# Scan units of one or two chunks, three output banks and VectorE's finish in the last image, taps loaded first, and new orders in a convolution + WKV kernel on eight cores

## The chip, the cores and the metric

The kernel runs on the eight cores of one Trainium2 chip. Each core computes four of the 32 images and exchanges nothing with the others. The time of a run is the device time in microseconds (us) of the slowest core. A core has TensorE (matmuls, shown as PE, its weight loads as PEld), VectorE (DVE), ScalarE (ACT), GpSimd (POOL) and SyncE (SP, which only issues DMAs here). They run at once, each through its own list of instructions in order, and are tied together by semaphores.

## What is computed

The input is x, 32 images of 96 channels by 56 x 56. Two residual blocks follow each other, each on a group normalization (32 groups of 3 channels):

```python
x = x + _L0_conv_ref(_gn(x), w3, w5, w7)          # depthwise 3x3, 5x5, 7x7 on 32 channels each
x = x + _L1_conv_ref(_gn(x), Wk, Wv, Wr, Wo, ln_g, ln_b, w_decay, u)

# _L1_conv_ref, over the T = 3136 pixels of an image in raster order:
k, v, r = xs @ Wk.T, xs @ Wv.T, xs @ Wr.T
x_bi = 0.5 * (wkv(w, u, k, v) + flip(wkv(w, u, flip(k), flip(v))))
h = sigmoid(r) * x_bi
h = (h - mean(h)) * rsqrt(var(h) + 1e-5) * ln_g + ln_b
out = h @ Wo.T
```

Here wkv is y_t = (S_t + e^u e^k_t v_t) / (Z_t + e^u e^k_t), where S and Z are running sums of e^k v and e^k that decay by e^w at each pixel.

## The kernel before, in words

An image is cut into 7 chunks of 448 pixels (CH), that is 8 image rows each. The work of an image goes through these steps, whose names stand in the orders below, as step.image.part.

The convolution: stats1, means1, scale1 (statistics of the first normalization), windows and mask (ScalarE and GpSimd prepare the input windows), high and low (they are split in two f16 parts), convolve.c.0-15 (TensorE, 216 matmuls in 6 pairs of groups), add (VectorE adds the result of a pair to the pixels), stats2, place, parts, aggregate, means2, norms2, scale2, weights2, bias (second normalization, folded into the projection weights wg and kvr_bias). The DMAs to.c.0-11 bring the pixels into ring, with channels on the partitions; SyncE issues the even ones in the first image, ScalarE the odd ones.

The WKV part: keys and values (TensorE), exp (ScalarE), biased and weigh (the product e^k v), then for each direction in turn scan (VectorE, two running sums of one unit, denominators and numerators, into the buffer states), sums (VectorE, adds the pixel's own term to both), invert (ScalarE, Ln and Exp on the denominators), quotient (GpSimd; in the second direction followed by an add to yfirst). A scan unit is one chunk: UNIT = 1, so NU = 7 units for a direction and DIRS = 14 for an image. The buffer states holds BUFS = 6 units, and a scan waits until the quotient of the unit six before it is done.

The output: receptance (TensorE), gate (ScalarE's sigmoid into th, and a product with yfirst by GpSimd), centre, square, variance, deviation (layer norm), scaled (VectorE, into hs), residual and project (TensorE, both into the bank o_ps: residual puts the image's pixels there, project adds the output), finish (ScalarE, adds the bias into res) and store. In the last image join (VectorE) takes the place of GpSimd's add and product, and the layer norm turns through three banks (ln_bank); o_ps is one bank, so a residual waits for the finish before it.

The order of steps on each engine is written out by hand in five strings (SP_ORDER, ACT_ORDER, POOL_ORDER, PE_ORDER, DVE_ORDER). The loads ahead of SP_ORDER are written in the code of SyncE (lines 647 to 659). ScalarE's gate needs another activation table than its Ln and Exp, so gates and logs load a table before and after the seven gates of an image.

## Time and profile before

| | us |
|---|---|
| median of 3 runs | 342.52 (340.78 to 343.11) |
| the profiled run, device time | 341.83 |
| its span on the slowest core, core 6 | 340.0 |
| spans of the eight cores | 332.4 to 340.0 |
| VectorE busy | 287.6 (85%), 442 instructions |
| TensorE busy | 283.1 (83%) |
| ScalarE busy | 216.6 (64%) |
| GpSimd busy | 173.3 (51%) |

The table is from the page of the profiled execution. Busy times of different engines overlap. An engine that is busy for a large part of a stretch while the others wait for it sets the pace there; what an engine waits for is read from the timeline, where each row may end in square brackets with the idle time before it and what ended it.

### The profile page before, as it was taken

To read this page: it belongs to the slowest core of one execution; us is meant where nothing else is said; L and a number is where in the kernel's file an instruction comes from. 1 tells how busy PE (TensorE), PEld (TensorE's weight loads), DVE (VectorE), ACT (ScalarE), POOL (GpSimd) and SP (SyncE) were. 2 spreads that over 40 slices of the span, in tenths; PEclk is the share of its full clock that TensorE was granted. 3 is DMA by queue.
4 is the path that set the end of the run, shared out by engine and by line. 5 is a ranking of instruction groups with operands and counts; after the bars stand their busy time and mean duration, and the time that the engine had idled before them with its cause. 6 is when DMAs were issued, how large, how long until landed. Compare 5 with 4: busy or idle time off the path is not lost. (4 is left out here: it accounts for less than half of the span.)

```text
span 340.0 us, 5044 instructions; the slowest of 8 cores (332.4 to 340.0 us)
## 1 busy us (share of the span) xinstructions
PE 283.1 (83%) x1546; PEld 164.3 (48%) x1546; DVE 287.6 (85%) x442; ACT 216.6 (64%) x404; POOL 173.3 (51%) x193
## 2 busy tenths in 40 slices
PE   0259995999738799999799999998899997929992
PEld 0249992665636554565366644663453332303330
DVE  2796460999999999999999999999947999999841
ACT  1391631586875577795878677578545777855871
POOL 0143630566386939795775786233549572242200
PEclk9999997999956999999999999999656997875997
DMA  7932474406414005203230001045200100000121
GB/s 184 320 109 74 96 104 132 141 3 105 98 31 142 3 8 135 65 21 102 45 68 24 0 22 53 0 81 84 48 21 2 41 20 20 13 8 20 40 64 48
DMA packets 14625, 22.06 MB, mean 65 GB/s; under 512 B 2176, under 2 KB 11264, under 8 KB 14592
## 3 DMA queue, kind: packets, MB, share of 16 engines
q1 hardware_dynamic: 13776, 21.07, 25.1%
q10 hardware_dynamic: 816, 0.60, 1.2%
q8 instruction: 14, 0.23, 0.3%
q14 instruction: 19, 0.16, 0.2%
HBM read 12.04 MB, written 4.82 MB: 50 GB/s over the span
## 5 line engine op out<-in xcount | busy, mean ns | idle before, releaser
L1301 DVE TENSOR_TENSOR_SCAN states<-decay_ps,states,terms 96x448 f32<-96x448 f32 x96 | 104.1, 1125 | 0.6
L975 PE MATMUL conv_ps<-planes,wmat_hi 128*128 128x196 f16 x576 | 82.0, 256 | 8.4 <-ACT wmat_hi L673 6.9
L975 PE MATMUL conv_ps<-planes,wmat_lo 128*128 128x196 f16 x288 | 73.6, 255 | 0.0
L975 PEld LDWEIGHTS conv_ps<-planes,wmat_hi 128*128 128x128 f16 x576 | 54.4, 101 | 26.5 <-issue 17.8
L1311 DVE SCALAR_TENSOR_TENSOR states<-terms,eu,states 96x896 f32<-96x896 f32 x56 | 64.8, 1179 | 0.9
L859 POOL TENSOR_TENSOR states<-states 96x448 f32<-96x448 f32 x28 | 34.9, 1248 | 57.1 <-ACT states L747 57.1
L857 POOL TENSOR_TENSOR yfirst<-states 96x448 f32<-96x448 f32 x28 | 33.9, 1220 | 29.4 <-DVE states L1311 13.2
L981 PE MATMUL v_ps<-ring,wg 96*96 96x448 f32 x80 | 43.8, 631 | 4.2 <-DMA ring<-xpix 4.1
L981 PE MATMUL k_ps<-ring,wg 96*96 96x448 f32 x88 | 44.3, 586 | 2.8 <-DVE wg L1258 1.3
L745 ACT ACTIVATE states<-states 96x448 f32<-96x448 f32 x56 | 31.7, 566 | 17.6 <-DVE states L1311 17.6
L1016 PE MATMUL ln_ps<-th,cst 96*96 96x448 f32 x48 | 26.1, 628 | 11.0 <-DVE th L1322 6.4
L747 ACT ACTIVATE states<-states 96x448 f32<-96x448 f32 x56 | 32.3, 577 | 1.8
L1027 PE MATMUL o_ps<-ring,cst 96*96 96x448 f32 x56 | 28.4, 591 | 1.5 <-ACT res L774 1.5
L838 POOL TENSOR_TENSOR planes<-xwin,planes 128x496 f16<-128x496 f32 (+2 forms) x24 | 26.3, 1096 | 6.4 <-ACT planes L712 6.4
L705 ACT ACTIVATE xwin<-xwin,scales_all 128x248 f32<-128x248 f32 (+2 forms) x48 | 26.2, 574 | 5.1 <-DVE xpix L1198 3.4
L975 PEld LDWEIGHTS conv_ps<-planes,wmat_lo 128*128 128x128 f16 x288 | 28.8, 100 | 0.3
L1198 DVE SCALAR_TENSOR_TENSOR xpix<-conv_ps,conv_scale,xpix 128x392 f32<-128x392 f32 x24 | 14.6, 610 | 16.6 <-PE conv_ps L975 16.6
L1032 PE MATMUL o_ps<-hs,wol 96*96 96x448 f32 x56 | 28.0, 582 | 0.0
L1021 PE MATMUL ln_ps<-sqh,cst 96*96 96x448 f32 x48 | 26.0, 626 | 1.2 <-ACT sqh L752 1.2
L757 ACT ACTIVATE ln_ps<-ln_ps,ln_eps 96x448 f32<-96x448 f32 x24 | 14.3, 595 | 19.9 <-PE ln_ps L1021 19.7
L862 POOL TENSOR_TENSOR yfirst<-yfirst,states 96x448 f32<-96x448 f32 x21 | 25.3, 1207 | 1.6
L868 POOL TENSOR_TENSOR th<-th,yfirst 96x448 f32<-96x448 f32 x21 | 24.6, 1178 | 2.1 <-ACT th L739 1.1
(126 smaller groups left out, 408.8 us busy)
## 6 DMA issues: line engine op xcount, KB each, us to landing
xpix<-in_pix_dram SPq DMA_DIRECT2D x12, 392.0 KB, 5.9
out_dram<-res SPq DMA_DIRECT2D x28, 168.0 KB, 1.9
ring<-xpix SPq DMA_DIRECT2D x42, 98.0 KB
xwin<-in_win_dram SPq DMA_DIRECT2D x4, 496.0 KB, 7.5
xwin<-in_win_dram SPq DMA_DIRECT2D x4, 480.0 KB, 5.7
xwin<-in_win_dram SPq DMA_DIRECT2D x4, 464.0 KB, 8.0
ring<-xpix ACTq DMA_DIRECT2D x6, 98.0 KB
terms<-in_taps_dram SPq DMA_DIRECT2D x1, 576.0 KB, 8.7
```

Source lines behind the costliest of these rows:

```text
L705: act.activation(w, w, ACT.Identity, bias=scales1_all[:, a.half, GROUPS + grp:GROUPS + grp + 1], scale=scales1_all[:, a.half, grp:grp + 1] ...
L745: act.activation(d, d, ACT.Ln).then_inc(s_ln, 1)
L747: act.activation(d, d, ACT.Exp, scale=-1.0).then_inc(s_rec, 1)
L838: pool.tensor_tensor(pair_win(planes[:, 1, :], t), pair_win(xwin, t), pair_win(planes[:, 0, :], t), ALU.subtract).then_inc(s_lo, 1)
L857: pool.tensor_tensor(mine, v, r, ALU.mult).then_inc(s_quot, 1)
L859: pool.tensor_tensor(v, v, r, ALU.mult).then_inc(s_quot, 1)
L975: last = pe.matmul(conv_ps[t % 2][:, side * PLANE:(side + 1) * PLANE], tap, view[:, bh:bh + BI, bw:bw + BJ], start=(at == 0), stop=(at == ...
L981: pe.matmul(ps[0:C, 0:CH], wg[:, b.half, i * C:(i + 1) * C], columns(b, j), start=True, stop=True).then_inc(done, 1)
L1027: pe.matmul(o_ps[0:C, 0:CH], cst[0:C, C_IDENT:C_IDENT + C], block_row(n, chunk_out(n, t)), start=True, stop=False)
L1032: pe.matmul(o_ps[0:C, 0:CH], wol[:, :], hs[:, n.count(NCH, t) % HS, :], start=False, stop=True).then_inc(s_o, 1)
L1301: dve.tensor_tensor_scan(state[:, buf(n, g), skip:size], aw.broadcast_to([C, size - skip]), pixels(term, n, g, 1, skip), first, ALU.mult, ...
L1311: dve.scalar_tensor_tensor(both, pixels(terms, n, g, pair=True), eu[:, 0:1], both, ALU.mult, ALU.add).then_inc(s_sums, 1)
```

## The change

Eight things change.

1. A unit is one or two chunks. Tables give the sizes for each image and direction: (1, 1, 2, 2, 1) and (1, 2, 2, 2) for image 0, (2, 2, 2, 1) and (1, 2, 2, 2) for images 1 and 2, (2, 2, 2, 1) and (1, 2, 2, 1, 1) for image 3. That is 9, 8, 8 and 9 units.
2. states is laid out as two rows of six chunks, so that a unit of two chunks is one range; a scan waits for the last unit that held any of its chunks.
3. In the last image the output turns through three banks (o_ps, k_ps, v_ps).
4. For chunks 4 to 6 of the last image there is no residual matmul, and VectorE does finish: it adds the pixels, the bias and the bank in one instruction.
5. VectorE does the last two quotients of the last image.
6. SyncE asks for the taps and the early constants before the pixels of image 0.
7. exp and biased of an image wait for the sums of the same chunks of the image before, by the new units.
8. All five orders are new.

The core of the diff:

```diff
-UNIT = 1
-NU = (NCH + UNIT - 1) // UNIT
-WC = UNIT * CH
-DIRS = 2 * NU
+FIRST_UNITS = ((1, 1, 2, 2, 1), (2, 2, 2, 1), (2, 2, 2, 1), (2, 2, 2, 1))
+SECOND_UNITS = ((1, 2, 2, 2), (1, 2, 2, 2), (1, 2, 2, 2), (1, 2, 2, 1, 1))
+TAIL_FINISH = 4
...
-        states = sb("states", [C, BUFS, 2, WC], F32)
-        den, num = states[:, :, 0, :], states[:, :, 1, :]
+        states = sb("states", [C, 2, BUFS * CH], F32)
+        den, num = states[:, 0, :], states[:, 1, :]
...
+        def out_bank(n, t):
+
+            return (o_ps, k_ps, v_ps)[t % 3 if n.r == IMAGES - 1 else 0]
...
-            load_pixels(Image(0))
-            sp.dma_start(cst[:, 0:C_EARLY], consts[:, 0:C_EARLY]).then_inc(s_const, 16)
             sp.dma_start(w32, w_taps).then_inc(s_wload, 16)
+            sp.dma_start(cst[:, 0:C_EARLY], consts[:, 0:C_EARLY]).then_inc(s_const, 16)
+            load_pixels(Image(0))
...
             def scan(n, g):
-                wait(dve, s_quot, n.count(DIRS, g + 1 - BUFS))
+                if (owner := last_owner(n, g)) is not None:
+                    m, h = owner
+                    dve.wait_ge(s_quot, done(m, h + 1))
+                    if h >= firsts(m):
+                        dve.wait_ge(s_ysum, done_second(m, h - firsts(m) + 1))
...
             def project_out(n, t):
                 pe.wait_ge(s_scaled, n.count(NCH, t + 1))
-                pe.matmul(o_ps[0:C, 0:CH], wol[:, :], hs[:, n.count(NCH, t) % HS, :],
-                          start=False, stop=True).then_inc(s_o, 1)
+                if in_tail(n, t):
+                    wait(pe, s_fin, n.count(NCH, max(0, t - 2)))
+                pe.matmul(out_bank(n, t)[0:C, 0:CH], wol[:, :], hs[:, n.count(NCH, t) % HS, :],
+                          start=in_tail(n, t), stop=True).then_inc(s_o, 1)
...
+            def quotient(n, g):
...
+                dve.tensor_tensor(v, v, den[:, span(n, g)], ALU.mult).then_inc(s_quot, 1)
...
+            def finish(n, t):
...
+                dve.scalar_tensor_tensor(to, o, wob[:, 0:1], x1, ALU.add, ALU.add).then_inc(s_fin, 1)
...
-    scaled.2.6 scan.3.8-10 sums.3.7-9 scan.3.11 join.3.7 sums.3.10 join.3.8 scan.3.12 sums.3.11 join.3.9-10
+    scaled.2.4 scan.3.4-5 sums.3.3-4 scaled.2.5 scan.3.6 sums.3.5 scan.3.7 scaled.2.6 join.3.4-5 sums.3.6 scan.3.8
+    sums.3.7 scaled.3.0 join.3.6 scaled.3.1 sums.3.8 quotient.3.7 scaled.3.2 join.3.7 quotient.3.8 scaled.3.3
+    join.3.8 scaled.3.4 finish.3.4 scaled.3.5-6 finish.3.5-6
```

The orders decide where the work stands, so three places are shown as the engines' lists have them. The line numbers of before and after differ; a name left of an arrow is what is written.

VectorE where the head ends, before: the biases of image 0 (kvr_bias), then the first add of image 1 (xpix<-conv_ps0) and the first scans.

```order
L1258 TENSOR_SCALAR wg<-wt,rsq2 96x288
L1259 SCALAR_TENSOR_TENSOR norms<-squares2,rsq2 96x16
L1264 COPY kvr_bias<-small_ps 96x3
L1265 TENSOR_REDUCE bnd<-small_ps 96x2
L1268 TENSOR_TENSOR worst<-worst,bnd 96x2
L1198 SCALAR_TENSOR_TENSOR xpix<-conv_ps0,conv_scale,xpix 128x392
L1207 BN_STATS bn2<-xpix 128x6
L1295 MEMSET states 96x2
L1301 SCALAR_TENSOR_TENSOR states<-decay_ps,terms 96x447 x2
```

The same place after:

```order
L1298 TENSOR_SCALAR wg<-wt,rsq2 96x288
L1299 SCALAR_TENSOR_TENSOR norms<-squares2,rsq2 96x16
L1238 SCALAR_TENSOR_TENSOR xpix<-conv_ps0,conv_scale,xpix 128x392
L1304 COPY kvr_bias<-small_ps 96x3
L1305 TENSOR_REDUCE bnd<-small_ps 96x2
L1308 TENSOR_TENSOR worst<-worst,bnd 96x2
L1247 BN_STATS bn2<-xpix 128x6
L1337 MEMSET states 96x2
L1343 SCALAR_TENSOR_TENSOR states<-decay_ps,terms 96x447 x2
```

The add now stands ahead of the copy of the biases; its statistics (bn2) still follow them.

ScalarE at the same time, before: DMAs to ring, windows of image 1 (128x240 are those of the 5x5 kernels, 128x232 those of the 3x3 ones), then scale2.0 (log_var2, rsq2).

```order
L606 DMA ring<-xpix 8x16x196 x2
L705 ACTIVATE xwin<-xwin,scales1_all 128x240
L712 ACTIVATE planes<-xwin 128x496
L705 ACTIVATE xwin<-xwin,scales1_all 128x240
L694 ACTIVATE log_var2<-small_ps,gn_eps 96x1
L695 ACTIVATE log_var2<-squares2,tiny 96x16
L697 ACTIVATE rsq2<-log_var2 96x17
```

The same place after:

```order
L734 ACTIVATE xwin<-xwin,scales1_all 128x240 x3
L793 ACTIVATE ew<-vecs 96x1
L794 ACTIVATE eu<-vecs 96x1
L796 ACTIVATE decay_ps<-ew 96x1
L797 ACTIVATE nw<-ew 96x1
L734 ACTIVATE xwin<-xwin,scales1_all 128x232
L635 DMA ring<-xpix 8x16x196
L741 ACTIVATE planes<-xwin 128x496
L723 ACTIVATE log_var2<-small_ps,gn_eps 96x1
L724 ACTIVATE log_var2<-squares2,tiny 96x16
L726 ACTIVATE rsq2<-log_var2 96x17
```

A window of the 3x3 kernels and the last DMA to ring now stand ahead of scale2.0. On SyncE's list the load of these windows (windows.1.0) stands one DMA to ring further ahead than before.

VectorE in the second direction of the last image, before, from the second unit of that direction on (a unit is two scans; L1301 scan, L1311 sums, L1318 and L1322 join, L1330 scaled):

```order
L1301 SCALAR_TENSOR_TENSOR states<-decay_ps,states,terms 96x448 x6
L1311 SCALAR_TENSOR_TENSOR states<-terms,eu,states 96x896 x3
L1301 SCALAR_TENSOR_TENSOR states<-decay_ps,states,terms 96x448 x2
L1318 TENSOR_TENSOR yfirst<-yfirst,states 96x448
L1322 TENSOR_TENSOR th<-th,yfirst 96x448
L1311 SCALAR_TENSOR_TENSOR states<-terms,eu,states 96x896
L1318 TENSOR_TENSOR yfirst<-yfirst,states 96x448
L1322 TENSOR_TENSOR th<-th,yfirst 96x448
L1301 SCALAR_TENSOR_TENSOR states<-decay_ps,states,terms 96x448 x2
L1311 SCALAR_TENSOR_TENSOR states<-terms,eu,states 96x896
L1318 TENSOR_TENSOR yfirst<-yfirst,states 96x448
```

The corresponding place after (L1343 scan, L1355 sums, L1362 and L1366 join, L1382 scaled):

```order
L1343 SCALAR_TENSOR_TENSOR states<-decay_ps,states,terms 96x896 x2
L1355 SCALAR_TENSOR_TENSOR states<-terms,eu,states 96x2x896
L1343 SCALAR_TENSOR_TENSOR states<-decay_ps,states,terms 96x448 x2
L1382 TENSOR_TENSOR hs<-ln_ps,th 96x448
L1362 TENSOR_TENSOR yfirst<-yfirst,states 96x448
L1366 TENSOR_TENSOR th<-th,yfirst 96x448
L1362 TENSOR_TENSOR yfirst<-yfirst,states 96x896
L1366 TENSOR_TENSOR th<-th,yfirst 96x896
L1355 SCALAR_TENSOR_TENSOR states<-terms,eu,states 96x2x896
L1343 SCALAR_TENSOR_TENSOR states<-decay_ps,states,terms 96x448 x2
L1355 SCALAR_TENSOR_TENSOR states<-terms,eu,states 96x2x448
L1382 TENSOR_TENSOR hs<-ln_ps,th 96x448
```

Before, the scans of four units and three sums stood ahead of the first join and followed each other; now a double unit's scans, its sums, a single unit's scans and a scaled stand ahead of it, and the second join is of two chunks. On ScalarE's list the seven gates of image 3 with their two table loads stood between invert.3.6 and invert.3.7, the last unit of the first direction and the first of the second; now they stand between invert.3.5 and invert.3.6, both of the second.

## Rows read from the trace of the kernel before

**Rows 1.** The page: its first line and VectorE's busy tenths in forty slices.
```profile
span 340.0 us, 5044 instructions; the slowest of 8 cores (332.4 to 340.0 us)
...
DVE  2796460999999999999999999999947999999841
```

**Rows 2.** Busy time by stretch: us, engines' busy us (x instructions), granted TensorE clock, DMA.
```profile
60.00:240.00 180.00, 163.74 (x993) 99.66 (x991) 176.85 (x241) 129.00 (x237) 115.80 (x125) 0.96 0.26 58
240.00:260.00 20.00, 19.35 (x44) 9.37 (x45) 14.35 (x26) 9.49 (x19) 13.10 (x10) 0.51 0.07 20
260.00:320.00 60.00, 50.40 (x102) 17.87 (x101) 57.27 (x65) 42.89 (x76) 24.68 (x20) 0.82 0.07 20
320.00:341.00 21.00, 12.96 (x34) 4.62 (x32) 7.08 (x18) 10.11 (x19) 2.31 (x2) 0.88 0.18 54
```

**Rows 3.** Groups by shape: busy us, mean ns, then idle before and its releaser.
```profile
L1301 DVE TENSOR_TENSOR_SCAN states<-decay_ps,states,terms 96x448 f32<-96x448 f32 x96 | 104.1, 1125 | 0.6
...
L859 POOL TENSOR_TENSOR states<-states 96x448 f32<-96x448 f32 x28 | 34.9, 1248 | 57.1 <-ACT states L747 57.1
...
L747 ACT ACTIVATE states<-states 96x448 f32<-96x448 f32 x56 | 32.3, 577 | 1.8
```

**Rows 4.** Timeline of VectorE: start us, us, instruction; tiny, then a run.
```profile
51.55 0.16 DVE L1264 COPY kvr_bias<-small_ps 96x3 f32<-96x3 f32 x1 [1.37 <-PE small_ps L953]
51.62 0.18 DVE L1265 TENSOR_REDUCE bnd<-small_ps 96x2 f32<-96x32 f32 x1
...
291.04 6.34 DVE L1301 TENSOR_TENSOR_SCAN states<-decay_ps,states,terms 96x448 f32<-96x448 f32 x6
297.30 3.25 DVE L1311 SCALAR_TENSOR_TENSOR states<-terms,eu,states 96x896 f32<-96x896 f32 x3
...
310.98 0.62 DVE L1322 TENSOR_TENSOR th<-th,yfirst 96x448 f32<-96x448 f32 x1
311.52 0.61 DVE L1318 TENSOR_TENSOR yfirst<-yfirst,states 96x448 f32<-96x448 f32 x1
```

**Rows 5.** Timeline of TensorE, pairs of 448 columns at full and at half clock.
```profile
193.48 0.91 PE L1027 MATMUL o_ps<-ring,cst 96*96 96x448 f32 x2
194.23 0.92 PE L1032 MATMUL o_ps<-hs,wol 96*96 96x448 f32 x2
...
249.74 1.70 PE L1021 MATMUL ln_ps<-sqh,cst 96*96 96x448 f32 x2
251.24 1.70 PE L981 MATMUL k_ps<-ring,wg 96*96 96x448 f32 x2
```

**Rows 6.** Timeline of VectorE in the hole of the body.
```profile
249.34 0.72 DVE L1258 TENSOR_SCALAR wg<-wt,rsq 96x288 f32<-96x288 f32 x1 [2.91 <-ACT rsq L697]
```

**Rows 7.** Timelines of TensorE and VectorE at the end of the head.
```profile
55.65 1.36 PE L981 MATMUL v_ps<-ring,wg 96*96 96x448 f32 x2 [4.14 <-DMA ring<-xpix]
...
60.10 0.62 DVE L1198 SCALAR_TENSOR_TENSOR xpix<-conv_ps,conv_scale,xpix 128x392 f32<-128x392 f32 x1 [8.12 <-PE conv_ps L975]
60.83 0.57 DVE L1207 BATCH_NORM_STATS2 bn<-xpix 128x6 f32<-128x392 f32 x1
61.34 1.08 DVE L1301 TENSOR_TENSOR_SCAN states<-decay_ps,terms 96x447 f32<-96x447 f32 x1
```

**Rows 8.** TensorE's first convolution; SyncE's queue; DMA issues of 40:50 (us to landing).
```profile
21.01 0.49 PE L975 MATMUL conv_ps<-planes,wmat_hi 128*128 128x196 f16 x2 [6.93 <-ACT wmat_hi L673]
...
43.11 0.46 SPq L627 DMA_DIRECT2D xwin<-in_win_dram  x1
...
xwin<-in_win_dram SPq DMA_DIRECT2D x1, 464.0 KB, 10.8
```

**Rows 9.** Timelines of the tail: ScalarE, TensorE, VectorE, ScalarE.
```profile
290.28 1.28 ACT L777 ACT_TABLE_LOAD   x1
...
304.69 1.81 PE L1016 MATMUL ln_ps<-th,cst 96*96 96x448 f32 x2 [6.43 <-DVE th L1322]
...
319.04 1.15 DVE L1311 SCALAR_TENSOR_TENSOR states<-terms,eu,states 96x896 f32<-96x896 f32 x1
...
334.04 0.63 ACT L774 ACTIVATE res<-o_ps,wob 96x448 f32<-96x448 f32 x1 [1.90 <-PE o_ps L1032]
```

345 lines of the change are left out of this document (187 added, 158 removed).

## The prediction

> **What bounds the kernel now.** I first read the page's digits for forty slices [rows 1]: VectorE is at 9 from the eighth slice to the thirty-seventh, but for a 4 and a 7 in the thirtieth and thirty-first, so the kernel has a head of about 60 us, a long body in which VectorE is full, and a tail. The table of stretches [rows 2] puts numbers to it. From 60 to 240 us VectorE is busy 176.85 of 180 us. From 240 to 260 it is busy 14.35 of 20, the one hole of the body. From 260 to 320 it is busy 57.27 of 60. In the last 21 us it is busy 7.08. So the idle time of the body is 3.15 + 5.65 + 2.73 = 11.5 us, and the rest of it is VectorE work, every microsecond of which stands on the path. TensorE is second: 163.74 of 180 us in the same body, that is 91%. It has little room, and this is the main doubt below.
>
> The hole is read from the timeline [rows 6]: VectorE waits 2.91 us for rsq of image 3 just after TensorE's clock fell. The granted clock is 0.51 in 240:260 [rows 2], that is the 1.2 GHz level for nearly all of it, and a pair of matmuls of 448 columns that starts 0.75 us after the one before it at full clock starts 1.50 us after it here [rows 5].
>
> **The change, part by part.**
>
> *Scan units.* Before there are 14 units of one chunk for each image, 56 in all. Now there are 9, 8, 8 and 9, that is 34, for the same 56 chunks. So 22 units go, and with each of them two scans, one sums, two passes of ScalarE and one quotient of GpSimd. What a joined instruction saves is its fixed part, which no row shows directly, so I work it out from starts [rows 4]. Six scans in a row take 6.34 us, 1.06 each, three sums 3.25 us, 1.08 each. A plain tensor_tensor of 448 elements starts 0.54 us before its follower, and two tiny ones start 0.07 us apart. So 448 elements cost about 0.54 - 0.07 = 0.47 us once over. A sums goes over 896 elements, 0.94 us, and leaves 0.14 fixed. A scan costs about twice the pass, 0.94, and leaves 0.12. One join saves 2 x 0.12 + 0.14 = 0.38 us, 22 of them 8.4 us. Bounds: nothing, if a scan's excess grows with its length (its 1.06 us is 2.25 passes of 0.47, and I only assumed 2); 0.07 for each of the three, 22 x 0.21 = 4.6 us; and upwards 0.18, the whole duration of the tiny reduction [rows 4], 22 x 0.54 = 11.9 us. I take 8.4, between them, since both remainders come out alike for unlike instructions. A loss I exclude: no element is added.
>
> The Trainium skill, "Vector Engine (DVE) Microarchitecture Reference", section 5.2, puts the fixed part of a built-in operation at about 75 ns once instructions overlap. By it the 66 saved instructions would be worth an estimated 5.0 us in place of 8.4, and the forecast would be 3.4 us later; the starts of the tiny pair agree with it, the scans and sums don't.
>
> ScalarE and GpSimd lose fixed parts too, but their idle time costs nothing: GpSimd is busy 115.80 of 180, ScalarE 129.00 [rows 2]. What a longer unit costs is delay: its two passes on ScalarE go from 0.58 us each to at most 1.16, its quotient from 1.25 to at most 2.5 [rows 3], so a unit comes out at most 2.4 us later. Where several units lie between, this is covered: a unit's place in states is needed again three units on, which is 6 us of VectorE and more. In the tail it is not.
>
> *Head.* The taps are asked for first, the pixels 0.9 us later. This frees VectorE's preparation from its place behind the statistics, but ScalarE must still do its eight activations that spread the taps, two window passes and a high part between its first scales and the first convolution, and the scales now come later with the pixels. The convolution started at 21.01 us, 6.93 us after TensorE was free, behind ScalarE's last spread [rows 8]. I price this at nothing, with 2 us to either side. What does move is the end of the head. VectorE idles 8.12 us until 60.10 for the first add of image 1, because the fourth part of that image's convolution stood behind the first keys and values, and these waited 4.14 us for the transfer to ring [rows 7]. Now it stands before bias.0, so the add and its statistics fall into idle time: 60.10 to 61.3, 1.2 us off the body. The first keys now precede the first values, so exp and the weighing by GpSimd end sooner and the first scan, at 61.34 before [rows 7], may start about 0.9 us earlier. Together 2.1 us.
>
> A new wait stands against it. The DMA to.0.11 and scale2.0 are now queued on ScalarE behind windows.1.8, which needs the 464 KB window load; this took 10.8 us to land [rows 8], and before, asked for at 43.11, landed about 53.9, with nothing of image 0 behind it on ScalarE. It is now asked for some 1.5 us sooner, ahead of to.0.8. As long as it lands by 51 us it costs nothing, since ring is the later one; at 53.9 keys would start near 58.3 in place of 55.65, 2.7 us late.
>
> *Tail.* Before, from the end of the last sums, 319.04 + 1.15 = 320.2, to the end of the last finish, 334.04 + 0.63 = 334.7, there are 14.5 us [rows 9]. Now the last two quotients are VectorE's (0.54 in place of 1.25), chunks 4 to 6 need no residual matmul, and three banks take the wait for finish away. My walk, by the durations of the same operations: ScalarE's passes 1.2 after the last sums, which wait about 0.4 for their turn behind deviation.3.2; quotient 0.6; scaled and join 1.8; centre 0.8; square 0.5; variance 0.8; deviation 1.1; scaled 0.6; project 0.8; finish 0.7 (an add from a convolution bank took 0.62 [rows 7], over 392 elements); with signals and ScalarE's turns between them 1.5: 10.8 us, 3.7 saved. But before that the order has a weak place. The gates of image 3, with two table loads of 1.28 us [rows 9], now stand between invert.3.5 and invert.3.6 in the second direction. VectorE has only one scan and one scaled as cover ahead of join.3.4, which needs a gate, and join.3.5, which needs a double quotient. sums.3.6 and scan.3.8 are queued behind these, and scaled.3.0 and join.3.6 behind a later table load and the double invert.3.6. I count 1.2 us there and 2.4 us at scaled.3.0, 3.6 in all, against 0.7 of waiting before. So the tail gives 3.7 - 2.9 = 0.8 us. Three added finishes and two quotients of VectorE lie in its idle time of the tail.
>
> *Middle.* The hole of 5.65 us may go, move or grow. Orders are new throughout; I leave 11.5 us of body idle as they are.
>
> **The sum.** The profiled span is 340.0. 340.0 - 2.1 - 8.4 - 0.8 = 328.7 us. The profiled run's device time was 341.83, 1.8 above its span: 330.5. It lies 0.7 below the median 342.52 of the runs shown: 331.2, so 331.
>
> **Rivals.**
>
> *TensorE becomes the bound.* It needs 163.74 us of busy time in the body's 180, some of it at the low clock; if VectorE needs 7 us less there, the same work is 95% of what is left. Any unevenness is then a wait of VectorE for an add or a weigh. For it: 91% is the mean over a body with uneven stretches; against it: up to the last convolution part fewer projections of image 2 and centres stand ahead of it now. If half of the 8.4 us is given back: 335.
>
> *The hole closes as well.* Where parts.3 finds TensorE in one run of work, the clock stays and 5.65 us go: 325. The page's row shows only one such place in the body, and other cores of the same run ended up to 7.6 us sooner [rows 1], so it is no necessity.
>
> *Scans scale with their length.* Then the joins save nothing measurable and 331 becomes 339, or 338 with the tail's bounds. The upper remainder of 2.25 passes speaks for it, the equal remainder of sums against it.
>
> *Slower: TensorE falls to half clock in more places.* Double units hand centre its input in larger lumps, with a longer idle ahead of them. Before the matmul that starts at 304.69 TensorE idled 6.43 us and then ran at 1.81 us [rows 9]. The one hole costs 5.65 us [rows 2, 6]. With two more of it the gain is spent, with three more the time is 331 + 17 = 348, which is the slower side; it decides from the third on. The Trainium skill, "TensorE: Matmul & The Clock Gate", Part 1, says that an idle stretch takes the clock to half; the trace agrees with its 0.51 [rows 2], and by that alone lumps could only hurt.
>
> **How the numbers follow.** Chances: the forecast 331 (its own range 327 to 335) 0.42; TensorE bound, about 335, 0.2; the hole closed, about 325, 0.17; no saving from joins, about 338, 0.1; more half clock, 340 to 350, 0.11. The range 322 to 340 leaves 2 in 10 out: the fourth rival above 340, and both gains at their upper bounds below 322. A measurement of this kernel tells about 1% from no change, that is 3.4 us. Faster than 339.1: 0.42 + 0.2 + 0.17 and some of the last two, 0.83. Slower than 345.9: 0.07. Between: 0.10.
>
> **What would show it.** In the profile after: 68 scans and 34 sums, the double ones at about 2.0 and 2.0 us (2.12 and 2.16 would be no saving), VectorE's busy time near 282 us, which is 287.6 less 8.4 and with 3 added in the tail. The first add of image 1 near 53 us, the first scan near 60.4. VectorE idle in the body near 11 us; above 18 it is TensorE or the clock. In the tail waits ahead of th and hs near the gates, and some 11 us from the last sums to the last finish. The prediction is wrong if ScalarE's wait for windows.1.8 moves the first scan past 63 us, if the double scans cost twice a single one, or if the granted clock is near 0.5 in more than one stretch of 20 us.

## The result, and the profile after

The changed kernel takes 338.3 us (median of 4 runs, 337.0 to 338.8) against 342.8 us: 0.9875 of before, with a 95% interval of 0.9827 to 0.9923. It is 4.5 us faster where 11.5 were forecast. Its profiled run took 336.98 us, 1.8 above its span.

The page after, first line and VectorE's tenths, as [rows 1] showed them of before:

```profile
span 335.2 us, 4790 instructions; the slowest of 8 cores (329.1 to 335.2 us)
...
DVE  0986552899999998999999899999689999998852
```

Busy time by stretch after (the columns of [rows 2]):

```profile
60.00:240.00 180.00, 167.36 (x991) 101.38 (x990) 173.19 (x193) 120.61 (x202) 109.15 (x99) 0.93 0.25 56
240.00:260.00 20.00, 17.02 (x47) 6.36 (x45) 15.50 (x22) 14.73 (x23) 12.34 (x6) 0.83 0.03 9
260.00:320.00 60.00, 51.53 (x107) 18.78 (x106) 55.78 (x51) 43.06 (x70) 20.74 (x11) 0.86 0.09 26
```

VectorE is still the full engine. Its groups by shape after, which answer to [rows 3]:

```profile
L1343 DVE TENSOR_TENSOR_SCAN states<-decay_ps,states,terms 96x896 f32<-96x896 f32 x38 | 76.6, 2058 | 0.4
L1355 DVE SCALAR_TENSOR_TENSOR states<-terms,eu,states 96x1792 f32<-96x1792 f32 x22 | 46.6, 2129 | 0.1
L1355 DVE SCALAR_TENSOR_TENSOR states<-terms,eu,states 96x896 f32<-96x896 f32 x12 | 15.3, 1281 | 0.3 <-issue 0.2
L1343 DVE TENSOR_TENSOR_SCAN states<-decay_ps,states,terms 96x448 f32<-96x448 f32 x14 | 15.3, 1132 | 1.2 <-POOL terms L875 1.0
```

A double scan lasts 2.06 us where two single ones took 2.25, a double sums 2.13 where two took 2.38. So the joins work. One core's stretches hide how much the cores differ, so from here on I use the mean over the eight cores of the profiled run, cut at four marks: the first scan, the end of the last sums, the end of the last finish, the end of the program. The parts add up to the mean span. Body stands for the stretch from the first scan to the end of the last sums.

| mean of 8 cores, us | to first scan | body | to last finish | to end | span | time (median) | ratio to before, 95% |
|---|---|---|---|---|---|---|---|
| before | 59.3 | 257.1 | 14.8 | 5.1 | 336.2 | 342.8 | |
| after | 62.1 | 251.7 | 12.5 | 6.7 | 333.1 | 338.3 | 0.983 to 0.992 |
| again | 61.8 | 253.7 | 12.5 | 6.8 | 334.8 | 339.3 | 0.985 to 0.995 |
| split | 62.6 | 268.0 | 12.4 | 6.8 | 349.8 | 354.2 | 1.032 to 1.039 |
| loads | 63.8 | 250.9 | 12.5 | 6.7 | 333.9 | 341.7 | 0.988 to 0.998 |
| statsfirst | 62.3 | 252.4 | 12.5 | 6.7 | 334.1 | 339.0 | 0.977 to 0.995 |
| head | 61.1 | 252.7 | 12.6 | 6.8 | 333.1 | 338.3 | 0.984 to 0.994 |
| late | 63.2 | 253.4 | 12.5 | 6.6 | 335.8 | 339.5 | 0.985 to 0.994 |
| ringfirst | 60.8 | 253.1 | 12.6 | 6.8 | 333.3 | 335.6 | 0.974 to 0.987 |
| judge | 62.4 | 253.9 | 12.8 | 4.0 | 333.1 | 336.7 | 0.976 to 0.989 |
| finact | 63.0 | 252.6 | 13.8 | 5.7 | 335.1 | 340.3 | 0.991 to 0.999 |
| quiet | 62.1 | 248.9 | 12.5 | 6.6 | 330.1 | 334.0 | 0.970 to 0.983 |
| quietsplit | 61.6 | 258.6 | 12.5 | 6.7 | 339.4 | 345.4 | 1.007 to 1.021 |
| noworst | 62.9 | 252.3 | 12.5 | 6.8 | 334.5 | 338.7 | 0.988 to 0.997 |
| best1 | 62.8 | 251.8 | 13.9 | 3.6 | 332.1 | 336.4 | 0.979 to 0.996 |
| best2 | 58.7 | 253.8 | 13.8 | 3.6 | 330.0 | 336.8 | 0.979 to 0.990 |
| best3 | 59.0 | 253.0 | 12.8 | 4.1 | 328.9 | 333.8 | 0.970 to 0.983 |

The changed kernel was profiled twice (after, again): its marks differ by 0.3 us in the head, by 2.0 in the body, and not in the tail. Within one execution the cores differ more: the first scan comes at 56.0 to 62.0 us before and at 59.3 to 64.9 after, so I take the mean of eight as good to about a microsecond, an estimate from this spread. Between before and after the body gave back 5.4 us (3.4 by again), the tail 2.3, but the head took 2.8 and the end 1.6.

The ratios are to the kernel before on the same chip. The runs come from three chips (again, split, loads and head from one; quietsplit, noworst and best3 from another; the rest from a third), on which the kernel before stands between 341.5 and 343.0 us, so a difference to again of a microsecond says nothing. The ratios, not the medians, leave out executions in a slower state of the chip (4 of 10 for loads, 3 of 10 for late, 2 of 9 for head and one each for statsfirst, ringfirst, judge, quiet, best2 and best3, the profiled ones of ringfirst and best3 among them); without these the median is 340.8 for loads, 338.4 for late, and lower by at most 0.6 for the others.

### The profile page after: what moved, and what is told of

Read it like the earlier page. It is cut to its first block and busy times, and to the rows that moved or that the text cites. A ratio compares the mean times of both kernels' runs of the same rounds, so it can differ in the third digit from the quotient of the medians.

```text
span 335.2 us, 4790 instructions; the slowest of 8 cores (329.1 to 335.2 us)
## 1 busy us (share of the span) xinstructions
PE 280.4 (84%) x1540; PEld 161.4 (48%) x1540; DVE 283.2 (84%) x377; ACT 208.9 (62%) x357; POOL 158.9 (47%) x151
## 5 line engine op out<-in xcount | busy, mean ns | idle before, releaser
L1343 DVE TENSOR_TENSOR_SCAN states<-decay_ps,states,terms 96x896 f32<-96x896 f32 (+1 forms) x52 | 91.9, 1808 | 1.6 <-POOL terms L875 1.0
L1355 DVE SCALAR_TENSOR_TENSOR states<-terms,eu,states 96x1792 f32<-96x1792 f32 (+1 forms) x34 | 61.8, 1830 | 0.5 <-issue 0.2
L890 POOL TENSOR_TENSOR states<-states 96x896 f32<-96x896 f32 (+1 forms) x15 | 27.8, 1856 | 47.1 <-ACT states L776 47.1
L888 POOL TENSOR_TENSOR yfirst<-states 96x896 f32<-96x896 f32 (+1 forms) x17 | 30.7, 1811 | 39.6 <-DVE states L1355 18.9
L774 ACT ACTIVATE states<-states 96x896 f32<-96x896 f32 (+1 forms) x34 | 27.6, 811 | 16.5 <-DVE states L1355 16.2
L752 ACT ACTIVATE terms<-k_ps,kvr_bias 96x448 f32<-96x448 f32 x28 | 18.5, 660 | 23.8 <-PE k_ps L1012 21.3
L776 ACT ACTIVATE states<-states 96x896 f32<-96x896 f32 (+1 forms) x34 | 27.8, 818 | 1.1
L1064 PE MATMUL o_ps<-ring,cst 96*96 96x448 f32 x46 | 25.3, 637 | 2.6 <-ACT res L803 2.6
L1012 PEld LDWEIGHTS k_ps<-ring,wg 96*96 96x96 f32 x88 | 13.9, 177 | 24.7 <-issue 19.1
L899 POOL TENSOR_TENSOR th<-th,yfirst 96x896 f32<-96x896 f32 (+1 forms) x12 | 23.7, 1977 | 2.2 <-ACT th L768 1.5
L893 POOL TENSOR_TENSOR yfirst<-yfirst,states 96x896 f32<-96x896 f32 (+1 forms) x12 | 23.8, 1980 | 0.9
```

The lines of the kernel that those rows point to most:

```text
L774: act.activation(d, d, ACT.Ln).then_inc(s_ln, 1)
L776: act.activation(d, d, ACT.Exp, scale=-1.0).then_inc(s_rec, 1)
L888: pool.tensor_tensor(mine, v, r, ALU.mult).then_inc(s_quot, 1)
L1012: pe.matmul(ps[0:C, 0:CH], wg[:, b.half, i * C:(i + 1) * C], columns(b, j), start=True, stop=True).then_inc(done, 1)
L1064: pe.matmul(out_bank(n, t)[0:C, 0:CH], cst[0:C, C_IDENT:C_IDENT + C], block_row(n, chunk_out(n, t)), start=True, stop=False)
L1343: dve.tensor_tensor_scan(state[:, start + skip:start + CH * chunks], aw.broadcast_to([C, CH * chunks - skip]), pixels(term, n, g, 1, skip) ...
```

## Experiments on the joins

**again** is the changed kernel once more, the base.

> The changed kernel as it is, the base of this set. Both theories: about 338 us, 4 to 5 us under the kernel before.

It came out at 339.3 us.

**split** takes the joins alone away:

```diff
-FIRST_UNITS = ((1, 1, 2, 2, 1), (2, 2, 2, 1), (2, 2, 2, 1), (2, 2, 2, 1))
-SECOND_UNITS = ((1, 2, 2, 2), (1, 2, 2, 2), (1, 2, 2, 2), (1, 2, 2, 1, 1))
+FIRST_UNITS = ((1,) * 7,) * 4
+SECOND_UNITS = ((1,) * 7,) * 4
 # and in the orders, for each double unit, its two chunks: scan.1.0 -> scan.1.0 scan.1.1
```

> The changed kernel with every scan unit of two chunks split into two of one, in the same place of the same orders; load order, VectorE's finishes and quotients of the tail, and three output banks stay. 22 units come back, with 44 scans, 22 sums and their passes. Theory (the joins pay in full on VectorE's path, and what is missing was lost at the two ends): VectorE's busy time 11 us up, from 281 to 292, and the time 9 to 11 us above the changed kernel, near 348, which is also above the kernel before. Rival A (TensorE is the bound of the body, so the joins' saving is swallowed by its waits): busy time up by the same 11 us, but VectorE's waits down by more than half of it, and the time at most 4 us above the changed kernel. Rival B (the new orders themselves, not the ends, cost what is missing): cannot be told from the theory by the time alone; the first scan and the stretch from the last sums to the flag tell.

354.2 us, 14.9 above again (the body 14.3 longer): rival A falls, and the step is larger than the theory's. VectorE's busy time in the body rose by 16.5 us (medians of the cores, 239.9 in after to 256.4). The groups of split, core 3, show where:

```profile
L1346 DVE TENSOR_TENSOR_SCAN states<-decay_ps,states,terms 96x448 f32<-96x448 f32 x96 | 102.4, 1123 | 0.6 <-POOL terms L878 0.4
L1358 DVE SCALAR_TENSOR_TENSOR states<-terms,eu,states 96x896 f32<-96x896 f32 x56 | 72.4, 1330 | 0.1
```

The scans last what they lasted before, but a single sums has a mean of 1330 ns, where before it was 1187 (median of the cores): 56 x 0.143 = 8.0 us more for the same instructions. The view of that line alone, in 160:168 on core 0, then GpSimd's timeline there:

```profile
L1358 DVE SCALAR_TENSOR_TENSOR states<-terms,eu,states x5: 1141/1143/3128, 160.5 to 166.8; 96x896 f32<-96x896 f32 x5
```
```profile
163.01 2.87 POOL L891 TENSOR_TENSOR yfirst<-states 96x448 f32<-96x448 f32 x2 [4.64 <-ACT states L779]
165.84 1.27 POOL L860 TENSOR_TENSOR xwin<-xwin,msk 128x120 f32<-128x120 f32 x1
```

Four of the five sums last 1.14 us (minimum and median), one 3.13: the fourth, which ends at 166.8 since the fifth starts there. It began near 163.7, while GpSimd ran two quotients back to back until 165.88, and ended 0.95 us behind them. The changed kernel has such a case in its tail, in every core. VectorE, then GpSimd, core 0 of after:

```profile
298.87 2.12 DVE L1362 TENSOR_TENSOR yfirst<-yfirst,states 96x448 f32<-96x448 f32 x1
301.10 0.62 DVE L1366 TENSOR_TENSOR th<-th,yfirst 96x448 f32<-96x448 f32 x1
```
```profile
298.44 2.08 POOL L890 TENSOR_TENSOR states<-states 96x896 f32<-96x896 f32 x1 [6.31 <-ACT states L776]
```

join.3.4 should last 0.61 us. It lasts 2.12 and ends 0.47 us after GpSimd's double quotient, whose end is 300.52. The page books this as VectorE busy, not as a wait. Taken over all lone instructions of one shape that last longer than they usually do, such excess is 10.3 us of VectorE in the kernel before, 8.8 after and 17.1 in split. Most of it falls on instructions with two tensors from SBUF (sums, joins, placed, worst), a part on some that take one tensor and a column from there (wg, the splitting of the taps), none on scans or on scaled and add, which have one input in PSUM. Each instruction of after that lasts over 0.15 us too long began while GpSimd was running one, and the excess is what was left of GpSimd's, less 0.1 to 0.2 us: join.3.4 began with 1.65 us left and lasts 1.52 longer, in every core; sums that began with 1.00, 0.59 and 0.54 left last 0.80, 0.44 and 0.34 longer. The Trainium skill, "SBUF — State Buffer", section "Who interferes with whom", states this: a VectorE instruction with two SBUF inputs and a GpSimd instruction that reads SBUF share a port that whoever starts first holds to its end. The rows agree, 2.12 in place of 0.61 us.

**quiet** tests it by making GpSimd's quotients and gates short. It leaves out the rest of their results, so it is for measuring only:

```diff
-                v, r = num[:, span(n, g)], den[:, span(n, g)]
-                mine = pixels(yfirst, n, g)
+                w = slice(0, None if n.r == 0 and g < firsts(n) else 16)
+                v, r = num[:, span(n, g)][:, w], den[:, span(n, g)][:, w]
+                mine = pixels(yfirst, n, g)[:, w]
 # and h, h, yfirst of gate likewise to [:, 0:16]
```

> The changed kernel with GpSimd's quotients and gates cut to 16 columns each (but for the first direction of image 0); their outputs are otherwise left out, all signals, orders and VectorE's own work stay. Theory (VectorE's instructions with two inputs in SBUF stand still while a GpSimd instruction reads SBUF; 8.8 us of VectorE's busy time in the changed kernel are such excess over the instruction's usual duration): the excess falls to 3 us or less, join.3.4 takes 0.61 in place of 2.13 us, single sums 1.14 and double ones 2.09 throughout, VectorE's busy time falls by 5 to 7 us and the time by as much, to about 332. Rival (the excess comes from VectorE itself, from ScalarE or from TensorE's use of PSUM): the same instructions last as long as before, and the time stays within 1 us, since none of VectorE's waits in the body is for GpSimd's quotients.

334.0 us, 5.3 under again; the excess fell from 8.8 to 2.3 us, VectorE's busy time in the body from 240.4 to 233.7. The same join in quiet, on core 5, with the instruction behind it, and the double sums there:

```profile
295.98 0.61 DVE L1363 TENSOR_TENSOR yfirst<-yfirst,states 96x448 f32<-96x448 f32 x1
297.40 0.62 DVE L1367 TENSOR_TENSOR th<-th,yfirst 96x448 f32<-96x448 f32 x1 [0.81 <-ACT th L768]
```
```profile
L1356 DVE SCALAR_TENSOR_TENSOR states<-terms,eu,states 96x1792 f32<-96x1792 f32 x22 | 45.3, 2069 | 0.1
```

So the port is shown. Its price in the changed kernel is about 5 us by the medians and 2.8 to 4.8 by the body, less whatever GpSimd's earlier results bring. VectorE's idle time in the body did not fall (13.0 in again, 14.3 here), since a part of what is saved comes back as other waits: behind join.3.4, which is 1.5 us shorter, VectorE now waits 0.81 us for ScalarE's gate.

**quietsplit** is split with the same cut.

> The run split with GpSimd's quotients and gates cut to 16 columns as in the run quiet (the rest of their outputs is left out). Split was 14.9 us above the changed kernel; 8.4 of it is the forecast's fixed part of 22 joins, and 8.5 us more of excess on VectorE's instructions with two SBUF inputs, mostly single sums, is the rest. Theory: with GpSimd silent the excess goes, single sums last 1.14 us throughout, and against the run quiet (334.0) only the fixed part is left, 7.5 to 9.5 us: near 342.5. Rival A (the joins' 14.9 us are all fixed parts, of scans, sums, quotients and passes, and the port has no share): near 349. Rival B (the fixed part is small and the port was nearly all): under 339.

345.4 us, 11.3 above quiet, between theory and rival A. By forms: scans 118.9 us in place of 114.0, that is 4.9 us for 44 instructions, 0.11 each; sums 64.0 in place of 59.7 (45.3 + 14.4), 4.3 for 22, 0.19 each. Together 9.2 us, at most 0.42 for a join where 0.38 was forecast; the excess, which was not quite gone, rose by 2.6 and holds part of the sums' share. Counted the other way, VectorE's busy time in the body rose by 10.6 us (233.7 to 244.3); less these 2.6 it is 8.0, or 0.36 for a join. The 3.6 us between split's step of 14.9 and this one of 11.3 (14.3 and 9.7 by the body) I put down to the port: joined instructions meet GpSimd less often.

**noworst** removes four tiny instructions with two SBUF inputs. In every core of after two of them are stretched, that of image 2 to 1.22 us and that of image 3 to 0.55 or 0.63 in place of 0.16, together 1.5 us (the expectation puts about that on one alone):

```diff
-                dve.tensor_reduce(bnd[:, :], small2[:, 8:40].rearrange("c (i j) -> c i j", j=16)[:, :, 0:NB2],
+                dve.tensor_reduce(bnds[:, :, b.r % IMAGES], small2[:, 8:40].rearrange("c (i j) -> c i j", j=16)[:, :, 0:NB2],
                                   AX_X, ALU.max).then_inc(s_bnd, 1)
-                dve.wait_ge(s_bnd, b.count(1, 1))
-                dve.tensor_tensor(worst[:, :], worst[:, :], bnd[:, :], ALU.max).then_inc(s_worst, 1)
 # judge takes the maximum over bnds once
```

> The changed kernel in which bias_and_bounds writes each image's bounds to columns of their own, and the maximum over the images is taken once in the judging chain, so that the four tiny instructions with two SBUF inputs (worst and bnd, 0.16 us each, one of which lasted 1.6 us in every core) are gone; all else stays, the result too. Theory (that instruction stood waiting for the port while GpSimd ran a quotient): VectorE's busy time 2.0 us less, the body as much shorter, and 0.3 us more in the chain behind the last finish: the time 1 to 2 us under the changed kernel. Rival (the stall passes to the next instruction with two SBUF inputs, as GpSimd's work is the same): the excess is as before, and the time within 0.5 us.

338.7 us against 339.3, no difference that can be told. VectorE's busy time in the body fell by 3.1 us, from 240.4 to 237.3, the excess from 9.2 to 6.2, so the stall did go. The body is 1.4 us shorter than in again and 0.6 longer than in after, and VectorE's idle time in it is 14.7 us, where after has 10.4 and again 13.0. Where the saved work went is not shown. That TensorE takes it is possible in a stretch in which it is as full as VectorE. The same part of the body, core 0 of before, core 1 of after and core 1 of quiet (before has other work in it, 279 matmuls for 326, as the orders are new):

```profile
128.00:180.00 52.00, 48.54 (x279) 27.94 (x278) 51.07 (x70) 40.29 (x75) 39.51 (x47) 1.00 0.30 69
```
```profile
130.00:180.00 50.00, 49.56 (x326) 30.84 (x325) 49.30 (x56) 39.01 (x67) 34.24 (x34) 1.00 0.25 52
```
```profile
128.00:178.00 50.00, 49.57 (x328) 31.09 (x327) 49.30 (x56) 38.82 (x67) 14.73 (x32) 1.00 0.24 53
```

TensorE is busy 49.56 of 50 us there after, 48.54 of 52 before, and VectorE 49.30. quiet says nothing on which of the two bounds it: no instruction of VectorE is stretched in this part of after, so there was nothing to gain.

## Experiments on the head

ScalarE in the changed kernel, core 0, then core 3:

```profile
51.03 0.58 ACT L734 ACTIVATE xwin<-xwin,scales_all 128x232 f32<-128x232 f32 x1 [3.81 <-DMA xwin<-in_win_dram]
51.04 0.62 ACTq L635 DMA_DIRECT2D ring<-xpix  x1
```
```profile
55.13 0.58 ACT L734 ACTIVATE xwin<-xwin,scales_all 128x232 f32<-128x232 f32 x1 [5.10 <-DMA xwin<-in_win_dram]
55.14 0.62 ACTq L635 DMA_DIRECT2D ring<-xpix  x1
```

windows.1.8 waits for its load, and to.0.11 and scale2.0 stand behind it. The load was not asked for sooner than before but later, at 43.9 us (mean; 42.9 before), as the work ahead of it was late too, and it landed at 53.2 (51.0 to 55.1; 52.5 before). wg of image 0 is made at 55.3 us (mean), 5.8 later than before; the aggregate of image 0, which does not depend on it, at 49.8 and in again 49.1, 2.5 to 3.2 later than the 46.6 of before. The first keys start at 57.4 in place of 54.0.

What they wait for last differs by core. On core 0, where the load landed at 51.0, it is ring. On core 6, where it landed at 53.9, TensorE idles behind scale2.0 and goes from the bias matmuls straight to the keys. TensorE of core 0, then of core 6 with its stretches (the third number from the end is the granted clock):

```profile
54.24 0.49 PE L984 MATMUL small_ps<-norms,wabs 96*96 96x16 f32 x4
55.13 0.96 PE L1012 MATMUL k_ps<-ring,wg 96*96 96x448 f32 x2 [0.40 <-DMA ring<-xpix]
```
```profile
56.66 1.02 PE L981 MATMUL small_ps<-negm,wg 96*96 96x1 f32 x6 [2.06 <-DVE norms L1299]
57.54 0.80 PE L984 MATMUL small_ps<-norms,wabs 96*96 96x16 f32 x4
58.34 1.78 PE L1012 MATMUL k_ps<-ring,wg 96*96 96x448 f32 x2
```
```profile
54.00:58.00 4.00, 1.94 (x16) 1.73 (x15) 1.05 (x3) 1.72 (x5) 0.00 (x0) 0.84 0.34 61
58.00:62.00 4.00, 4.00 (x8) 1.71 (x8) 0.91 (x4) 0.94 (x2) 0.00 (x0) 0.50 0.70 220
```

Behind an idle of 2.06 us the clock of core 6 falls to the 1.2 GHz level, 0.84 in the first stretch and 0.50 in the second, and the same four bias matmuls take 0.80 us where core 0 needs 0.49. Cores 1, 3 and 4 do as core 6 does; these four are the ones with a first scan past 63 us.

**loads** and **statsfirst** ask for the latter. loads swaps the first loads back; statsfirst also puts VectorE's statistics back ahead of the preparation:

```diff
+            load_pixels(Image(0))
+            sp.dma_start(cst[:, 0:C_EARLY], consts[:, 0:C_EARLY]).then_inc(s_const, 16)
             sp.dma_start(w32, w_taps).then_inc(s_wload, 16)
-            sp.dma_start(cst[:, 0:C_EARLY], consts[:, 0:C_EARLY]).then_inc(s_const, 16)
-            load_pixels(Image(0))
 # statsfirst, VectorE's order
-    stats1.0.0-1 prepare.0.0 stats1.0.2 prepare.0.1 negate1.0 prepare.0.2 means1.0 split.0.0
+    stats1.0.0-2 negate1.0 means1.0 prepare.0.0-2 split.0.0
```

> The changed kernel with the first loads asked for as before: pixels, constants, taps. Theory: the taps' load ahead of the pixels makes the first statistics 4 us late (8.29 in place of 4.31 us on the profiled core), and the convolution of image 0 behind them by 2 to 4 us; with the old order the last part of image 0 and the first aggregate come 1.5 to 3.5 us sooner (50.3 to about 47.5), but only part of it reaches the first scan, because ScalarE stands at windows.1.8 for its window load: 1 to 2 us of gain. Rival (the order of the loads is free, as the forecast had it, since ScalarE's and VectorE's own work on the taps sets the first convolution): the aggregate stays within 0.5 us and so does the time.

> The changed kernel with pixels, constants, taps asked for in the order of before, and VectorE's stats1.0.2, negate1.0 and means1.0 ahead of prepare.0.0 as before. The run loads changed the first alone and won nothing, since the statistics then stood behind the preparation that waits for the taps. Theory (the statistics, not the taps, start the chain to the first convolution): scale1.0 on ScalarE at about 12 in place of 14.8 us, the first add of image 0 and the aggregate 1.5 to 2.5 us sooner (49.4 to 47.5), the first scan 1 to 2 us sooner unless the ring waits for the window load; the time 1 to 2 us less. Rival (ScalarE's spreading of the taps sets the first convolution in any order): the aggregate within 0.5 us and so the time.

loads: aggregate at 50.0, time 341.7, so the theory falls in that form; the statistics then stood behind prepare.0.0, which waited 3.6 to 4.8 us for the taps. statsfirst: scale1.0 at 12.25 us on ScalarE of the slowest core in place of 14.81, the aggregate at 48.5, 0.6 to 1.3 us sooner, and the first scan at 62.3, no sooner at all: behind it the window load still decided. Of the remaining 1.9 us a part lies in ScalarE's new order, in which spread.0.0 stands ahead of scales.0 and waits for VectorE's preparation. On core 0 of statsfirst this wait is 1.81 us and the first convolution starts at 21.51, where on core 0 of before it started at 20.46:

```profile
14.34 1.33 ACT L702 ACTIVATE wmat_hi<-terms,cst 128x512 f16<-128x512 f16 x2 [1.81 <-DVE terms L1167]
```

**head**, **late** and **ringfirst** undo ScalarE's queue step by step:

```diff
 # head, ScalarE
-    decays.0 windows.1.8 to.0.11 high.1.1 scale2.0 exp.0.0
+    decays.0 to.0.11 high.1.1 scale2.0 windows.1.8 exp.0.0
 # late: windows.1.8 ahead of windows.1.9, and SyncE
-    to.0.6 windows.1.0 to.0.8 to.0.10 pixels.2
+    to.0.6 to.0.8 to.0.10 windows.1.0 pixels.2
 # ringfirst: late, and in load_windows
+                if (a.r, k) == (1, 0):
+                    sp.wait_ge(s_ring[0], 16 * GROUPS)
```

> The changed kernel with to.0.11, high.1.1 and scale2.0 ahead of windows.1.8 on ScalarE. Theory: ScalarE stood 3.81 us for the window load until 51.03, and VectorE's weights2.0 3.11 us behind it; without that, wg of image 0 is made 2 to 3 us sooner (53.1 to 50.5 on the profiled core) and the first scan and the whole time 2 to 3 us sooner, if the fourth part of image 1's convolution, which now gets its last windows no later than before, does not become late. Rival: keys and values need the ring's load, and GpSimd's mask and low of image 1 stand ahead of weigh.0.0, so wg is sooner and the first scan isn't: the time stays within 0.7 us.

> The changed kernel with to.0.11, high.1.1 and scale2.0 moved ahead on ScalarE as in the run head, and now also windows.1.8 behind exp.0.1 and biased.0.1, and the load windows.1.0 asked for behind to.0.8 and to.0.10. In the run head wg of image 0 came 3.8 us sooner but the first scan only 0.9, because keys then waited up to 2.83 us for the transfer to ring until 56.2. Theory (the 464 KB load asked for ahead of to.0.8 and to.0.10 holds the ring transfers back, since they share the DMA engines): ring is complete by 51 to 53 us, keys start there, the first scan comes 3 to 4 us sooner than in the changed kernel (62 to 58.5, mean of the cores) and the time goes down by 2 to 4 us, to about 335.5. Rival (ring is late by its own transfers, the windows load has nothing to do with it): keys stay near 56 and the time within 1 us of the run head.

> The run late with one thing more: the load windows.1.0 is asked for only when ring of image 0 is complete. In the run late it was asked for 0.6 us ahead of the last ring transfer, which then took until 59.2 us; in the changed kernel that transfer was issued at 51.0, when the load had just landed, and needed 4 us; in the run head it was issued at 47.4, in the middle of the load, and needed until 56.2. Theory (a ring transfer that finds the 464 KB load on the DMA engines waits for all of it): with nothing ahead of it the last ring transfer, issued near 48, lands near 52, before wg is made, TensorE has no wait before the keys and keeps its full clock, keys start at about 55, and the first scan at about 59 in place of 62 on the mean of the cores; the time 2 to 3 us under the changed kernel. Rival (the ring transfers are slow for another reason, such as their own number on the queues): keys stay at 56 to 59 and the time at 338 to 340.

head: wg 3.0 us sooner than in again (52.1), the first scan 0.7: the rival, nearly. Keys wait for ring instead, on every core. late is no better than head, with a first scan at 63.2. On core 0 its last ring transfer was issued 0.65 us behind the window load (SyncE, ScalarE, TensorE of core 0):

```profile
48.48 0.45 SPq L656 DMA_DIRECT2D xwin<-in_win_dram  x1
```
```profile
49.13 0.62 ACTq L635 DMA_DIRECT2D ring<-xpix  x1
```
```profile
59.24 1.03 PE L1012 MATMUL k_ps<-ring,wg 96*96 96x448 f32 x1 [4.16 <-DMA ring<-xpix]
```

Ten microseconds for a 98 KB transfer, which needs four in the changed kernel (51.04 to 55.13), where it is issued when the load has landed and 5.4 us behind the transfer before it. ringfirst differs from late in the window load alone. There the keys start 8.1 us behind the issue of that transfer (mean, 6.3 to 10.0), in late 9.9 (8.2 to 11.1): the load ahead of it costs some 2 of the ten, not six. The first scan comes at 60.8 in place of late's 63.2, and the time is 335.6, 3.8 us under again by medians. The theory's direction is shown, its size not: of the first six cores of best2, which has the same edit, four started their keys by 55 us, two only at 56.6 and 58.0, with no window load ahead of them. There the transfers to ring are slow by themselves, on core 2 (keys at 58.0) and core 3 (52.9) of best2:

```profile
48.00:50.00 2.00, 2.00 (x27) 2.00 (x27) 0.80 (x5) 0.62 (x1) 0.78 (x3) 1.00 0.56 70
```
```profile
48.00:50.00 2.00, 2.00 (x27) 2.00 (x26) 1.31 (x8) 0.39 (x1) 0.12 (x1) 1.00 0.60 116
```

The last number is GB/s: from 44 to 50 us core 2 moves 62 to 70, core 3 90 to 116, both with nothing but transfers to ring asked for in that time. Why is open.

## Experiments on the tail and the end

**judge** spreads the judging chain into VectorE's waits:

```diff
-    sums.3.7 scaled.3.0 join.3.6 scaled.3.1 sums.3.8
+    sums.3.7 judged.3.0-1 scaled.3.0 judged.3.2 join.3.6 scaled.3.1 judged.3.3 sums.3.8
...
-    join.3.8 scaled.3.4
+    join.3.8 judged.3.4 scaled.3.4
 # TensorE: breaches.3 ahead of project.3.2; judged.3.0 to 3.4 are the instructions of judge
```

> The changed kernel with the chain of small instructions that judges the bounds taken from behind the last finish and spread into VectorE's waits of the tail (ahead of scaled.3.0, join.3.6, sums.3.8 and scaled.3.4), its matmul ahead of project.3.2. Theory (with finish on VectorE this chain of 1.25 us stands behind it and the end of the program follows the flag by 5.6 us): the end comes 1.0 to 1.4 us sooner at the same time of the last finish, the time about 338. Rival (the end follows the last store, or the engines' own way out, not the flag): the time stays within 0.4 us, and the flag is written some 8 us before the last finish at no use.

336.7 us, 2.6 under again. The end of VectorE in after, then in judge, each core 0:

```profile
327.72 0.68 DVE L1393 SCALAR_TENSOR_TENSOR res<-o_ps,wob,ring 96x448 f32<-96x448 f32 x1 [0.39 <-PE o_ps L1071]
328.33 0.14 DVE L1399 TENSOR_SCALAR viol<-worst 96x1 f32<-96x1 f32 x1
...
329.45 0.15 DVE L1410 TENSOR_SCALAR flag<-small_ps 1x1 int32<-1x1 f32 x1 [0.28 <-PE small_ps L1089]
```
```profile
323.75 0.14 DVE L1414 TENSOR_SCALAR flag<-small_ps 1x1 int32<-1x1 f32 x1
...
330.80 0.68 DVE L1393 SCALAR_TENSOR_TENSOR res<-o_ps,wob,ring 96x448 f32<-96x448 f32 x1 [0.39 <-PE o_ps L1071]
```

The flag ends 1.2 us behind the last finish in after. Before, VectorE wrote it while ScalarE made the last finish at 334.04 [rows 9]:

```profile
334.16 0.15 DVE L1347 TENSOR_SCALAR flag<-small_ps 1x1 int32<-1x1 f32 x1 [1.85 <-PE small_ps L1050]
```

In both kernels the program ends 5.5 us behind the flag (mean of the cores). In judge the flag is 7.6 us ahead of the last finish, and the end comes 4.0 us behind the last finish in place of 6.7. That is 2.7 us, more than the chain's own 1.2, because with the flag behind the finish the end follows the flag, 1.2 + 5.5 = 6.7 us behind the finish, and with the flag out of the way something else decides, 4.0 behind it. What that is is not shown; the last store lands 3.0 us behind the finish, and in best1 and best2, where it lands 2.1 behind, the end comes at 3.6.

**finact** gives the three finishes back to ScalarE (`TAIL_FINISH = 7`, residual.3.4 to 3.6 ahead of their project, finish.3.4 to 3.6 on ScalarE).

> The changed kernel with the last three finishes given back to ScalarE, and their residual matmuls to TensorE; the three output banks, VectorE's two quotients and all else stay. Theory (VectorE's finishes shorten the way to the last store but push the judging chain behind them, so they give nothing): the last finish 0.3 to 1.5 us later than in the changed kernel, the flag 0.5 to 1.5 us sooner, the time within 1.2 us of the changed kernel. Rival (they carry most of what the tail gained): last finish and time 2 us or more above the changed kernel.

340.3 us, 1.0 above again; the last finish 1.3 us later behind the last sums, the end 1.1 sooner behind that. By these two marks VectorE's finishes are worth 0.2 us, by the medians a microsecond at most.

**best1**, **best2** and **best3** put the winners together: best1 is late and judge, best2 is ringfirst, statsfirst and judge, both with variance.3.5-6 ahead of project.3.4 and finish.3.4 behind scaled.3.6; best3 is ringfirst, statsfirst, judge and noworst without that move.

> The runs late and judge together, with variance.3.5 and variance.3.6 ahead of project.3.4 on TensorE and finish.3.4 behind scaled.3.6 on VectorE. Theory: 2 to 4 us from the head, 1.2 from the flag, 0.7 from the last finish, together 4 to 6 us under the changed kernel, near 333.5. Rival: an earlier first scan is given back in the body, where image 1 and later are held by TensorE; then 2 us and near 337.

> The edits of ringfirst, statsfirst and judge together, with variance.3.5 and variance.3.6 ahead of project.3.4 and finish.3.4 behind scaled.3.6. Theory: 3 to 5 us from the head, 2.5 from the judging (as the run judge showed), together 5 to 7 us under the changed kernel, near 333, and 9 us under the kernel before. Rival: TensorE or its clock takes the earlier start back; then no more than the 3 us of the run best1.

> The edits of ringfirst, statsfirst, judge and noworst together; TensorE's variance and VectorE's finish.3.4 stand where the changed kernel has them, since in best1 and best2 their move made the last finish 1.3 us later after the last sums. Theory: mean of the cores 1.5 to 2.5 us under best2 (329.6), that is 327.5, and the time near 334, 7 to 8 us under the kernel before; the last finish 12.5 to 12.8 us behind the last sums and the end 4.0 behind that. Rival (what is left on the slowest core is set by when its ring transfer lands and by TensorE's clock, which these edits don't touch): the time stays at 336 to 337.

best1 reached 336.4 and best2 336.8, where 333.5 and 333 were expected. Their end (3.6) and best2's head (58.7) are as expected, best1's head (62.8) is no better than late's, and the last finish comes 1.3 us later behind the last sums than in after, since three project and finish pairs now follow one another. best2's mean over the cores fell to 330.0, its slowest core stood at 335.1: that core's keys had waited for ring until 58.0. best3 is at 333.8 us, 0.9764 of before with 0.970 to 0.983, which is 9.2 us under before and about 5 under the changed kernel. Its cores span 324.1 to 334.1 us.

## Why the prediction was right and wrong

By the four marks the forecast was: 2.1 us less in the head; body 8.4 less for the joins and 2.9 more for the waits in the tail that lie ahead of the last sums, so 5.5 less; 3.7 less to the last finish; nothing at the end. Measured, after and again: first scan 2.8 and 2.5 later; body 5.4 and 3.4 less; 2.3 less; end 1.6 and 1.7 more. So the mean span of after fell by 3.2 us where 11.3 were forecast, and 4.9 of the missing 8.1 are the head, 1.6 the end, 1.4 the last finish, 0.1 the body. That the body came out by after is in part luck, as again has 2.0 less.

- **What bounds it**: right, VectorE in the body: in split 16.5 us more of VectorE's work made it 16.3 longer.
- **The joins' fixed part**: right in size, 0.36 to 0.42 for 0.38 a join, 0.11 for a scan's 0.12. The rival that scans scale with their length is refuted (2.06 for 2.25). The 75 ns of the Trainium skill, "Vector Engine (DVE) Microarchitecture Reference", section 5.2, are too few here: 8.0 to 9.2 us over 66 instructions is 0.12 to 0.14 each, and the measurement decides.
- **What I did not price is the port.** A longer instruction meets GpSimd less often, but a double quotient of GpSimd holds VectorE longer. The wait at join.3.4 and join.3.5, forecast at 1.2 us for a late quotient, came as 1.5 us of stretched join.3.4. Without joins the new orders would have been 11.4 us slower than before (354.2 against 342.8); 6.8 of it is such excess (17.1 against 10.3).
- **The head** is the step that failed. Two terms of it were put at nothing. "I price this at nothing, with 2 us to either side", on the new start of the head, was 2.5 to 3.2 us at the aggregate. The wait for windows.1.8 was named, and priced at nothing for a load that lands by 51 us and at 2.7 for one that lands at 53.9, but the sum has no term for it, since the load was to be asked for some 1.5 us sooner. It was asked for 1.0 later and landed at 53.2, and the keys started 3.4 us later than before. On core 6 the load landed at 53.9 and the keys started at 58.34, the forecast's 58.3, but not on its way: ring was not the later one there, the bias matmuls at half clock were. The first add of image 1 at 53.51 us on core 0 (55.8 on the mean) was worth nothing, since the first scan then waited for keys. The condition "past 63 us" was met on four of eight cores. The sum has an error of its own here: the add and its statistics stood ahead of the first scan [rows 7], so their 1.2 us could only have come out as an earlier first scan, and "the first scan near 60.4" has only the 0.9 of the keys.
- **The tail's walk**: 10.8 us forecast, 12.5 measured on core 0 (315.86 to 328.40), mis-sized by 1.7: finish.3.4 stood 1.50 us for TensorE with scaled.3.5 behind it. The wait at scaled.3.0 was 2.03 us, forecast 2.4. After, core 0:

```profile
311.32 0.62 DVE L1382 TENSOR_TENSOR hs<-ln_ps,th 96x448 f32<-96x448 f32 x1 [2.03 <-ACT ln_ps L788]
...
323.01 0.68 DVE L1393 SCALAR_TENSOR_TENSOR res<-k_ps,wob,ring 96x448 f32<-96x448 f32 x1 [1.50 <-PE k_ps L1071]
```
- **The end** was a missing term: finish was moved to VectorE in front of the judging chain. "Three added finishes ... lie in its idle time of the tail" is true and beside the point: the flag moved from 0.36 us ahead of the last finish to 1.19 behind it, and the end with it, 1.6 us.
- **Rivals**: TensorE as the bound is refuted for the body by split, and open for the 50 us in which both engines are full. The hole of 240:260 shrank (VectorE 15.50 for 14.35, clock 0.83 for 0.51) but did not close, and 0.6 us of idle time stand in the ten ahead of it, where before had none. More half clock did not come in the body: 0.93, 0.83 and 0.86 in the three stretches, where before had 0.96, 0.51 and 0.82.
